# Another order of the steps in which an attention kernel prepares its first head group

## The diff under test

It permutes the calls in the preparation's lists and moves each block's later work by one step.

- VectorE's step: before reduction, normalisation, query work, maxima, evacuation, low key part, low context part; after normalisation, low context part, reduction, low key part, evacuation, maxima, query work.
- The lags (in half steps behind a block's first half) of square, reduction, normalisation, turn, high and low part grow by one each; so the turn of block 5 moves from the loop into the tail.
- The query work: its square and variance in step 0 instead of 1; both powers ahead of all key powers on GpSimd; the scaling in step 5 instead of 8, the turn in 6 instead of 8; ScalarE's four copies one each in steps 7 to 10 instead of two each in 9 and 10. Two context turns move between the two query projections.
- The tail is put in another order, with the first head's maxima 12 to 15 together and half projection 5 of group 1 behind the turn of the maxima; those maxima use four PSUM banks instead of two (the two of the scores as well, once the context chunks are out of them).
- The second head's first stack is issued after the first head's last chunk instead of before it.

```diff
-        SQ, RED, NORM, TURN, HIGH, LOW = 1, 2, 5, 5, 5, 6
+        SQ, RED, NORM, TURN, HIGH, LOW = 2, 3, 6, 6, 6, 7
...
+        def max_bank(n, u):
+            return (ps_m + ps_e)[u % 4] if isinstance(n, int) and n == 0 else ps_m[u % 2]
# SyncE
             sp.wait_ge(s["kv_ps"], HV)
             constant_rows(1)
-            stack(sp, 1, 0)
             stack_chunk(3)
-            for c in range(1, NC4):
+            for c in range(NC4):
                 stack(sp, 1, c)
# GpSimd
+            pool.wait_ge(s["qvar_ready"], 1)
+            for t in range(QT):
+                part = slice(t * H, (t + 1) * H)
+                pool.tensor_tensor(qrs[:, part], qv[:, part], mhalf[:], ALU.pow).then_inc(s["qpow_ready"], 1)
             for b in range(NB):
                 key_scale(0, b)
-                if b < 2:
-                    part = slice(b * H, (b + 1) * H)
-                    pool.wait_ge(s["qvar_ready"], 1)
-                    pool.tensor_tensor(qrs[:, part], qv[:, part], mhalf[:], ALU.pow).then_inc(s["qpow_ready"], 1)
# ScalarE
             for k in range(HV):
                 if k + CTX_AHEAD < CHUNKS:
                     ctx_high(k + CTX_AHEAD)
-                queries(k)
-                values(0, k)
                 if at(k, SQ) is not None:
                     square(0, at(k, SQ))
+                values(0, k)
+                queries(k)
                 if at(k, HIGH) is not None:
                     high(0, at(k, HIGH), True)
+            square(0, NB - 1)
+            high(0, NB - 3, True)
             high(0, NB - 2, True)
             values(1, 0)
             high(0, NB - 1, True)
# VectorE
             for k in range(HV):
+                if at(k, NORM) is not None:
+                    norm(0, at(k, NORM))
+                if k + CTX_AHEAD < CHUNKS:
+                    ctx_low(k + CTX_AHEAD)
                 if at(k, RED) is not None:
                     reduce(0, at(k, RED))
-                if at(k, NORM) is not None:
-                    norm(0, at(k, NORM))
-                queries(k)
+                if at(k, LOW) is not None:
+                    low(0, at(k, LOW), True)
+                evacuate(0, k)
                 for m in first_maxima(k):
                     row_max(0, m)
-                evacuate(0, k)
-                if at(k, LOW) is not None:
-                    low(0, at(k, LOW), True)
-                if k + CTX_AHEAD < CHUNKS:
-                    ctx_low(k + CTX_AHEAD)
-            norm(0, NB - 2)
+                queries(k)
+            norm(0, NB - 3)
             reduce(0, NB - 1)
-            low(0, NB - 3, True)
             row_max(0, 4)
             row_max(0, 5)
-            low(0, NB - 2, True)
-            norm(0, NB - 1)
-            evacuate(1, 0)
+            norm(0, NB - 2)
+            low(0, NB - 3, True)
             row_max(0, 6)
             row_max(0, 7)
+            evacuate(1, 0)
+            norm(0, NB - 1)
+            low(0, NB - 2, True)
             evacuate(1, 1)
+            row_max(0, 8)
+            row_max(0, 9)
             low(0, NB - 1, True)
-            for m in range(8, 12):
-                row_max(0, m)
+            row_max(0, 10)
+            row_max(0, 11)
             evacuate(1, 2)
             evacuate(1, 3)
-            row_max(0, 12)
-            row_max(0, 13)
+            for m in range(12, 16):
+                row_max(0, m)
+            minus_max(0)
             evacuate(1, 4)
-            row_max(0, 14)
-            row_max(0, 15)
-            minus_max(0)
             max_rows(0, 0)
             evacuate(1, 5)
# TensorE, max_unit
-                if not (isinstance(n, int) and n == 0 and u < 2):
+                if n == 0:
+                    wait(pe, "mx_ready", u - 3)
+                    if u == 2:
+                        pe.wait_ge(s["clo_ready"], CHUNKS)
+                else:
                     pe.wait_ge(s["mx_ready"], n * MXU + u - 1)
# TensorE, its lists
...
-                if k == 8:
+                if k == 6:
                     turn_queries()
                 if at(k, TURN) is not None:
                     turn(0, at(k, TURN), True)
+            max_unit(0, 0, 0, 4)
+            max_unit(0, 0, 0, 5)
+            turn(0, NB - 3, True)
+            max_unit(0, 0, 0, 6)
+            max_unit(0, 0, 0, 7)
             project(1, 0)
             turn(0, NB - 2, True)
-            max_unit(0, 0, 0, 4)
-            max_unit(0, 0, 0, 5)
             project(1, 1)
-            max_unit(0, 0, 0, 6)
-            max_unit(0, 0, 0, 7)
             turn(0, NB - 1, True)
...
+            for m in range(8, 12):
+                max_unit(0, 0, 0, m)
+            project(1, 2)
+            project(1, 3)
+            for m in range(12, 16):
+                max_unit(0, 0, 0, m)
             project(1, 4)
-            project(1, 5)
             pe.wait_ge(s["rows"], 5)
             turn_max(0)
+            project(1, 5)
```

More of the change, by code:

```diff
@@ L612, in queries @@
             def queries(k):
-                if k == 1:
+                if k == 0:
                     act.wait_ge(s["qc_ready"], 1)
                     act.activation(qsq, q, ACT.Square).then_inc(s["qsq_ready"], 1)
-                if k in (9, 10):
-                    i = k - 9
+                if k in (7, 8, 9, 10):
+                    i, copy = divmod(k - 7, 2)
                     act.wait_ge(s["par_ready"], 1)
@@ L621, in queries @@
                     src = ps_m[i][:].rearrange("p (g l) -> p g l", g=2)
-                    for dst in (qT[:, 2 * i:2 * i + 2, :], qTh.rearrange("p (g l) -> p g l", g=NG)[:, 2 * i:2 * i + 2, :]):
-                        act.activation(dst, src, ACT.Identity, bias=qn[:, 1:2], scale=qn[:, 0:1]).then_inc(s["qT_ready"], 1)
+                    dst = (qT, qTh.rearrange("p (g l) -> p g l", g=NG))[copy][:, 2 * i:2 * i + 2, :]
+                    act.activation(dst, src, ACT.Identity, bias=qn[:, 1:2], scale=qn[:, 0:1]).then_inc(s["qT_ready"], 1)
             def dca_act(t):
@@ L717, in evacuate @@
                 if hv % 2 == 0 and (gp or hv // 2 >= KR):
-                    dve.wait_ge(s["kn_ready"], gp * NB + hv // 2 - KR + 1)
+                    earlier = hv // 2 - KR if hv // 2 >= KR else max(b for b in range(NB) if b % KR == hv // 2) - NB
+                    dve.wait_ge(s["kn_ready"], gp * NB + earlier + 1)
                 half = slice(hv % 2 * 2 * G, (hv % 2 + 1) * 2 * G)
@@ L758, in row_max @@
                 dve.wait_ge(s["ms_ready"], n * MXU + u + 1)
-                dve.reduce_max(mx[:, t, kb:kb + 1], ps_m[u % 2][:, 0:keys_in(kb)], AX.X).then_inc(s["mx_ready"], 1)
+                dve.reduce_max(mx[:, t, kb:kb + 1], max_bank(n, u)[:, 0:keys_in(kb)], AX.X).then_inc(s["mx_ready"], 1)
             def minus_max(n):
@@ L846, in queries @@
                     dve.tensor_scalar(qv, qv, 1.0 / HD, 1e-6, ALU.mult, ALU.add).then_inc(s["qvar_ready"], 1)
-                if k == 8:
+                if k == 5:
                     dve.wait_ge(s["qpow_ready"], 2)
@@ L1127, in max_unit @@
                     pe.wait_ge(kst_in[h % 2][kb // 2], g * 96 + 48 * (h // 2 + 1))
-                if not (isinstance(n, int) and n == 0 and u < 2):
+                if n == 0:
[3 more added lines that the diff above has]
+                else:
                     pe.wait_ge(s["mx_ready"], n * MXU + u - 1)
-                pe.matmul(ps_m[u % 2][:, 0:m], qg[0:3 * HD, h, t * P:(t + 1) * P], kst[h % 2][0:3 * HD, kb * BK:kb * BK + m],
+                pe.matmul(max_bank(n, u)[:, 0:m], qg[0:3 * HD, h, t * P:(t + 1) * P], kst[h % 2][0:3 * HD, kb * BK:kb * BK + m],
                           start=True, stop=True).then_inc(s["ms_ready"], 1)
@@ L1252, in _ @@
                 last.then_inc(s["q_ps"], 1)
-            ctx_turn(2)
-            ctx_turn(3)
+                if t == 0:
+                    ctx_turn(2)
+                    ctx_turn(3)
             for k in range(HV):
@@ L1264, in _ @@
                     turn(0, at(k, TURN), True)
+            max_unit(0, 0, 0, 4)
[3 more added lines that the diff above has]
+            max_unit(0, 0, 0, 7)
             project(1, 0)
             turn(0, NB - 2, True)
-            max_unit(0, 0, 0, 4)
-            max_unit(0, 0, 0, 5)
             project(1, 1)
-            max_unit(0, 0, 0, 6)
-            max_unit(0, 0, 0, 7)
             turn(0, NB - 1, True)
[L1273 to L1278, removed]
+            for m in range(8, 12):
[4 more added lines that the diff above has]
+                max_unit(0, 0, 0, m)
             project(1, 4)
-            max_unit(0, 0, 0, 14)
-            max_unit(0, 0, 0, 15)
-            project(1, 5)
             pe.wait_ge(s["rows"], 5)
             turn_max(0)
+            project(1, 5)
             pe.wait_ge(s["kthi_ready"], NB)
```

## The program it belongs to

```python
kv_dca = (y_dca @ Wkv_dca + bkv_dca)...            # the last 16 context rows: their own small attention
q  = _ln((x @ Wq + bq).reshape(b, s1, H, HD), qn_w, qn_b)            # x: 256 x 512, 16 heads of 32
kv = concatenate([y_main @ Wk + bk, y_main @ Wv + bv]).reshape(b, s2, H, 2 * HD)   # y_main: 4080 x 256
k  = _ln(kv[..., :HD], kn_w, kn_b);  v = kv[..., HD:]
ctx = softmax(q k^T * HD ** -0.5) v  + the small attention
x = x + ctx @ Wo + bo
x = x + mixer(_layernorm(x));  x = x + routed_ffn(_layernorm(x))
```

## Where the time went without the edit

| | |
|---|---|
| median of 3 runs | 728.71 us |
| profiled execution, its own time | 722.1 us |
| its span, instructions | 720.4 us, 13740 |
| busy: TensorE, VectorE, ScalarE, GpSimd | 653.8, 498.2, 367.2, 287.6 us |
| mean granted clock of TensorE | 0.981 |

### Profiler output for the unedited kernel

How to read it: one execution, slowest core, us unless ns; L and a number is a source line. 1 busy time by engine, 2 the same in 40 slices (tenths; PEclk the granted TensorE clock), 3 DMA queues, 4 the chain that set the end, 5 groups by cost and what they waited for, 6 DMA issues and landing times. The chain is left out here.

```text
span 720.4 us, 13740 instructions
## 1 busy us (share of the span) xinstructions
PE 653.8 (91%) x5261; PEld 513.1 (71%) x5261; DVE 498.2 (69%) x938; ACT 367.2 (51%) x703; POOL 287.6 (40%) x230
## 2 busy tenths in 40 slices
PE   4788789989999999999899888899799799999997
PEld 2686657866768657778565565599546689999996
DVE  5778866786667876778779972348933567777773
ACT  3375355775456764576755556137611553444440
POOL 1196177875568854878655644200001000000000
PEclk9999999999999999999999999989999899999999
DMA  9465632235232253332395441136203133343300
GB/s 265 111 223 177 132 87 61 52 77 132 57 72 60 45 138 73 73 69 49 94 224 133 118 140 46 3 149 169 77 1 81 50 122 121 121 121 121 121 1 30
DMA packets 49131, 71.97 MB, mean 100 GB/s; under 512 B 18459, under 2 KB 30155, under 8 KB 48939
## 3 DMA queue, kind: packets, MB, share of 16 engines
q1 hardware_dynamic: 43755, 64.81, 34.1%
q10 hardware_dynamic: 5312, 6.29, 3.4%
HBM read 40.69 MB, written 5.00 MB: 63 GB/s over the span
## 5 line engine op out<-in xcount | busy, mean ns | idle before, releaser
L553 POOL TENSOR_TENSOR probs_room<-probs_room 128x512 f32<-128x512 f32 x128 | 168.7, 1335 | 136.7 <-PE ps_o L1179 112.5
L759 DVE TENSOR_REDUCE row_max<-ps_m 128x1 f32<-128x512 f32 (+1 forms) x256 | 168.0, 683 | 57.0 <-PE ps_m L1130 54.8
L653 ACT ACTIVATE probs_room<-ps_e 128x512 f32<-128x512 f32 x256 | 148.9, 598 | 101.5 <-PE ps_e L1159 97.9
L1130 PE MATMUL ps_m<-k_stack,q_group 96*128 96x512 f32 (+1 forms) x256 | 111.7, 447 | 10.9 <-DVE row_max L759 7.4
L1159 PE MATMUL ps_e<-q_group,k_stack 99*128 99x256 f32 x512 | 110.1, 300 | 7.7 <-ACT probs_room L653 4.7
L1159 PEld LDWEIGHTS ps_e<-q_group,k_stack 99*128 99x128 f32 x512 | 88.4, 190 | 33.0 <-ACT probs_room L653 12.0
L520 POOL TENSOR_TENSOR k_rstd<-k_var,minus_half 128x16 f32<-128x16 f32 x32 | 96.0, 2999 | 2.5
L1130 PEld LDWEIGHTS ps_m<-k_stack,q_group 96*128 96x128 f32 x256 | 47.1, 189 | 38.0 <-DVE row_max L759 19.5
L1179 PE MATMUL ps_o<-probs_room,ones_hd 128*32 128x256 f32 x512 | 51.8, 388 | 1.0 <-POOL probs_room L553 1.0
L1019 PE MATMUL ps_kv<-w_group,ctx_T_hi 128*128 128x256 f32 x216 | 39.3, 283 | 0.1
L1169 PE MATMUL ps_o<-probs_room,v 128*32 128x256 f32 x512 | 39.0, 392 | 0.0
(11 more groups left out here) (363 smaller groups left out, 1413.6 us busy)
## 6 DMA issues: line engine op xcount, KB each, us to landing
k_stack<-k_T_hi SPq DMA_DIRECT2D x128, 128.0 KB, 2.4
k_stack<-k_T_lo SPq DMA_DIRECT2D x64, 128.0 KB, 2.4
down_rows<-L_ffn_down_proj_w SPq DMA_DIRECT2D x8, 704.0 KB, 8.0
v<-ctx SPq DMA_DIRECT2D x8, 512.0 KB, 5.5
gate_rows<-L_ffn_gate_proj_w SPq DMA_DIRECT2D x8, 512.0 KB, 4.0
up_rows<-L_ffn_up_proj_w SPq DMA_DIRECT2D x8, 512.0 KB, 5.3
x<-L_attn_W_in ACTq DMA_DIRECT2D x14, 256.0 KB, 3.5
w_scratch<-k_stack SPq DMA_DIRECT2D x1, 2048.0 KB, 8.9
```

The lines of the kernel that those rows point to most:

```text
L553: pool.tensor_tensor(prs[:, pair % 2, :], probs(n * UN + 2 * j), probs(n * UN + 2 * j + 1), ALU.add).then_inc(s["pair_ready"], 1)
L653: act.activation(probs(i), ps_e[u % 2][:], ACT.Exp).then_inc(s["p_ready"], 1)
L759: dve.reduce_max(mx[:, t, kb:kb + 1], ps_m[u % 2][:, 0:keys_in(kb)], AX.X).then_inc(s["mx_ready"], 1)
L1130: pe.matmul(ps_m[u % 2][:, 0:m], qg[0:3 * HD, h, t * P:(t + 1) * P], kst[h % 2][0:3 * HD, kb * BK:kb * BK + m], start=True, stop=True).the ...
```

## Expected

No single engine was taken to fill the preparation: VectorE steps in fixed order and TensorE waits for it. Gains 3.3 + 1.5 + 1.0 less 1.3 give 4.5 us, so 724.2 us, range 720.8 to 728.8 us.

## On the chip

New time over old: 1.0145, so slower.

The kernel became slower: 734.89 us (median of 4 runs) against 728.99 us, a ratio of 1.0145 with a 95% interval of 1.0097 to 1.0192. The ratio is an estimate of its own and not the quotient of the two medians, which is 1.008; by either the kernel is slower, and the lowest of its four times (732.18 us) lies above the highest of the four before (729.34 us). The profiled execution took 732.18 us, with a span of 730.1 us against 720.4 us, so the two traces show a loss of 9.7 us.

What follows compares the result with a forecast made beforehand.

Steps and rivals of the forecast that it cites:

- its 3.3 us of wait: First head group's preparation: TensorE's 3.3 us wait for the low context part, made last in VectorE's step, should nearly go.
- GpSimd's power gets more room: Preparation: later key normalisation and moved query work take back about 1.5 us of TensorE's 4.6 us wait for normalised keys.
- waits for the key stack: Tail: four maxima banks and the last stack chunk issued earlier take back 1 us of TensorE's 1.9 us wait.
- The extra block: Block 5's turn, rounding and low part move from the loop into the tail, costing about 1.3 us.
- reaches the end: Behind the first scores nothing is changed, so the 4.5 us gain was expected to reach the kernel's end.
- The rival that was named: Tail: extra block delays its start, second head's stacks come late; some 3 us lost, 731.5 us; slower by over 0.5%: 0.13.

## Looking back

### Why the prediction was wrong

The forecast was 724.2 us, 4.5 us faster; measured were 734.89 us, with a ratio of 1.0145 (1.0097 to 1.0192): slower.

The main cause: the low context part, now first in VectorE's step, waits for ScalarE's high part of the same chunk, which stands in ScalarE's list behind work that the evacuation at the end of VectorE's previous step releases. The two engines take turns instead of working side by side. In the changed kernel VectorE waits 13.9 us for the high context part, where no such wait was listed before, and the 16 half steps of the loop take 47.2 us instead of 38.5. With only the low part put back to the end of the step, no such wait was listed, the loop took 39.2 us and the kernel 729.59 us; with only the low part moved to the front in the old kernel, the wait was 16.1 us, the loop took 48.4 us and the kernel 740.21 us, a ratio of 1.0231. Both directions are shown. With VectorE's new order kept and the high part moved forward in ScalarE's list, the wait was 7.5 us and the kernel took 729.91 us.

Of the 9.8 us by which the first scores, the end of the preparation, came later in the two traces (94.76 for 84.94 us), 0.2 us lie ahead of the loop, 6.9 us in half steps 0 to 11, 1.8 us in steps 11 to 15, and 0.9 us in the tail. With TensorE kept busy by extra multiplications in its waits, and its clock full through the loop, steps 0 to 11 took the same 35.5 us, but steps 11 to 15 took 9.7 us instead of 11.7: the 1.8 us go with the lower clock, and the 6.9 us do not. The lower clock in turn goes with the turns: it followed TensorE's waits of 3.4 and 3.5 us for normalised keys, and with the low part back at the end these waits fell from 10.6 to 4.7 us in all, and the clock was 1.00 from 38 to 78 us.

Point by point:

- "With the low context part first in the step, its 3.3 us of wait should nearly go." This is the step that failed. TensorE's wait for the low part was read, but not what the low part itself needs. An operation at the head of a list is early only if its input is; here the input was the latest thing in ScalarE's step. TensorE's wait fell only to 2.8 us, and VectorE got one of 13.9 us. Nor did most steps have anything to gain: the 3.3 us were two waits in steps 0 and 1, where the query work and the work ahead of the loop held VectorE up, and in the other steps TensorE did not wait for the low part, as the kernel before shows:

```profile
28.78 0.63 PE L1052 MATMUL ps_e<-ident,v 128*128 128x128 f32 x4 [1.73 <-DVE ctx_T_lo L839]
...
32.43 0.63 PE L1052 MATMUL ps_e<-ident,v 128*128 128x128 f32 x4 [1.58 <-DVE ctx_T_lo L839]
```

  The Trainium skill says on the page "PSUM — Partial Sum Buffer", in "Engine vs sequencer instructions", that the queues of ScalarE, VectorE and GpSimd are strictly first in, first out; the trace agrees, as VectorE stood idle 2.94 us for the low part although the reduction behind it in its list had had its squares since 50.32 us, 3.5 us earlier.
- That GpSimd's power gets more room, and 1.5 of the 4.6 us of waits for normalised keys come back, was half right. VectorE's waits for squares (3.6 us) and powers (1.6 us) did vanish, also in the run with the low part last. The lag cannot be the reason for the powers: reduction and normalisation of a block were three half steps apart before and after (lags 2 and 5, then 3 and 6). The query powers, 2.9 us each, no longer stand between those of the first blocks, which fits, but was not tried alone. But TensorE's wait for normalised keys rose from 4.6 to 10.6 us (7.2 and 3.4), since each normalisation stands in VectorE's list behind a step that waits for ScalarE.
- Of the 1.9 us of waits for the key stack 1 us was to go; 0.3 us went, and 1.6 us were left.
- The extra block was to cost the tail 1.3 us. The tail grew by 0.9 us, and 0.3 us of waits went from it, so the size was about right.
- That what is gained or lost ahead of the first scores reaches the end held for this pair of traces: 9.8 us at the first scores, 9.7 us at the end of the span. Over all eight traces the stretch behind the first scores took 633.1 to 639.9 us, so a single pair could have shown some microseconds more or less.
- The rival that was named, a tail delayed by the extra block and by the second head's stacks, did not happen: that head's first maxima began at 95.01 us, a quarter of a microsecond behind the first scores.

What the rest of the change is worth: with the low part last again the ratio was still 1.0080 (1.0043 to 1.0117). The loop was then nearly as fast as before, but the third chunk of the key stack landed 5.6 us after its issue, with a 512 KB store of the queries issued ahead of it, TensorE waited 3.70 us for it, and the tail gave 2.8 us back. With that store moved behind the stacks as well, on another chip, that wait was 0.18 us and the ratio 0.9989 (0.9954 to 1.0025). So the lags, the query work, the order of the tail, the four banks and the late store together moved nothing that could be measured. In the kernel before the same copy behind the same store took 5.2 us to land, and TensorE waited 0.46 us for it; so it was not the store alone, but the store with the changed order, that cost the time. A late store in the kernel before was not tried.

### What to carry to other kernels

Before an operation is moved to the front of an engine's list, ask what makes its input, and what stands ahead of that in the other engine's list; if the last operation of one list releases the other list, and the first operation of the next round waits for the end of it, the two engines take turns. A wait of the busiest engine names only the last releaser; the cost of a new order is read from the releaser's own waits. Look also at where a wait stands before taking it as a gain: 3.3 us in the first two steps are no gain in the other fourteen. And a tail has more than one chain: after the loop was mended, a transfer that TensorE had waited for 0.46 us before cost it 3.70 us.

### What the runs showed of the hardware

- TensorE's granted clock fell to 0.60 and 0.50 in stretches of 4 us after waits of 3.4 and 3.5 us, the lower of its two levels (1.2 for 2.4 GHz) for most or all of the stretch, while the kernel before stayed at 1.00 with waits of up to 1.7 us in the loop. Extra multiplications in those waits kept it at 1.00. The length of the wait alone did not decide it: after a wait of 2.6 us ahead of the same turn of keys the clock stayed at 1.00 in the run with the low part put back alone and was 0.69 from 62 to 66 us in the one with the late store as well. The Trainium skill's page "TensorE: Matmul & The Clock Gate", in "What's actually happening", says that the throttled state is the default and that activity releases it; the trace agrees, as the clock fell after idle stretches and did not where multiplications filled them.
- The loss by the clock was small, about 1.9 us, although the stretches at the lower level covered much of 58 to 74 us (0.60, 0.83, 0.50 and 0.82 in its four stretches of 4 us). What TensorE lost in the first of them cost nothing: it then waited 3.47 us for normalised keys all the same.
- A stack copy of 128 KB that usually lands 2.4 us after its issue took 5.6 us behind a store of 512 KB that was issued 4.4 us ahead of it, with two other copies of 128 KB between; in the kernel before it took 5.2 us, 3.8 us behind the store, and in the changed kernel, 5.9 us behind it, 2.5 us. The Trainium skill's page "Trainium Kernel Development and Optimization", in "Key Constraints", says that transfers issued from the queues of SyncE, ScalarE and GpSimd run on the same 16 DMA engines and interleave. These numbers agree with a sharing of engines, but copy and store were both issued by SyncE, so no run here shows it for several queues.
- A 128-column multiplication of f32 data appears as two in the trace: 26 of them as 52 records, in 5.97 us.
